# Capsule routing: three row gathers under way, remainders on GpSimd, empty slots skipped, the table behind the rows

## What was changed

- Three gathers are under way instead of two, and `split_rest` moves from VectorE (by block) to GpSimd (by tile): the loop waits for the gather three back, issues the next one, then subtracts in the tile that has landed.
- An empty slot now gets an index beyond the table; the gather's bounds check leaves the row out. GpSimd clears the destination first.
- All 20 table pieces are issued after the last row.
- Of the parameters 330 KB are loaded; `wT` and the spread bias are made on TensorE and copied by ScalarE.
- A new list gives the order of the stages on all engines; group 0 stands further ahead of group 1 in it.

```diff
-EARLY_PIECES = 4
-ROWS_UNDER_WAY = 2
-PARAMS = {"w": K * D, "wT": K * D, "bias_all": K * D, "bias_rows": D, "bias_col": K, "row0": D}
+EARLY_PIECES = 0
+ROWS_UNDER_WAY = 3
+PARAMS = {"w": K * D, "bias_rows": D, "bias_col": K}
+ROW_PARAMS = {"bias": K * D, "row0": D}
...
 ORDER_TEXT = """
...
         def _(pool):
+            nc.gpsimd.memset(exact[:, 0:TILES, 0, :], 0.0).then_inc(rows_cleared, 1)
             pool.wait_ge(newest_index_ready, 1)
...
+            nc.gpsimd.memset(exact[:, TILES:, 0, :], 0.0).then_inc(rows_cleared, 1)
+            pool.wait_ge(rows_cleared, 2)
             pool.wait_ge(index_ready, 1)
-            for n in range(GROUPS * TILES):
+            for n in range(GROUPS * TILES + ROWS_UNDER_WAY):
                 g, t = divmod(n, TILES)
-                if n >= ROWS_UNDER_WAY:
-
-                    before = n - ROWS_UNDER_WAY
+                before = n - ROWS_UNDER_WAY
+                if before >= 0:
                     pool.wait_ge(rows_landed[before % (ROWS_UNDER_WAY + 1)], 16 * (before // (ROWS_UNDER_WAY + 1) + 1))
-                nc.gpsimd.indirect_dma_start(
-                    out=exact[:, n, 0, :], out_offset=None, in_=table,
-                    in_offset=bass.IndirectOffsetOnAxis(ap=index[:, g, t:t + 1], axis=0)
-                ).then_inc(rows_landed[n % (ROWS_UNDER_WAY + 1)], 16)
+                if n < GROUPS * TILES:
+                    nc.gpsimd.indirect_dma_start(
+                        out=exact[:, n, 0, :], out_offset=None, in_=table,
+                        in_offset=bass.IndirectOffsetOnAxis(ap=index[:, g, t:t + 1], axis=0), bounds_check=ITEMS - 1, oob_is_err=False
+                    ).then_inc(rows_landed[n % (ROWS_UNDER_WAY + 1)], 16)
+                if before >= 0:
+                    nc.gpsimd.tensor_tensor(exact[:, before, 1, :], exact[:, before, 0, :], high_half(exact[:, before, 0, :]),
+                                            ALU.subtract).then_inc(rest_ready, 1)
...
-            nc.vector.tensor_scalar_min(index[:, :, :].rearrange("p g t -> p (g t)"), index_ps, float(ITEMS - 1)).then_inc(index_ready, 1)
+            then(nc.vector.tensor_scalar(outside[:, :], index_ps, 0.5, OUTSIDE, ALU.is_lt, ALU.mult))
+            nc.vector.scalar_tensor_tensor(index[:, :, :].rearrange("p g t -> p (g t)"), index_ps, float(ITEMS - 1), outside[:, :],
+                                           ALU.min, ALU.add).then_inc(index_ready, 1)
...
-                if stage == "split_rest":
-                    b, here = g * BLOCKS + i, tiles_of(g, i)
-                    wait_rows(dve, tiles_to(g, i))
-                    nc.vector.tensor_tensor(exact[:, here, 1, :], exact[:, here, 0, :], high_half(exact[:, here, 0, :]), ALU.subtract
-                                            ).then_inc(rest_ready, 1)
-                elif stage == "split_low":
-
-                    b, here = g * BLOCKS + i, tiles_of(g, i)
-                    dve.wait_ge(rest_ready, b + 1)
+                if stage == "split_low":
+
+                    here = tiles_of(g, i)
+                    dve.wait_ge(rest_ready, tiles_to(g, i))
...
+            for k in range(K):
+                here = slice(k * D, (k + 1) * D)
+                last = nc.tensor.transpose(logits_ps[0][:, here], w[:, here], ident)
+            last.then_inc(w_turned, 1)
+            pe.wait_ge(ones_ready, 1)
+            mm(logits_ps[1][:, :], ones_row[:, :], bias_row, True, True).then_inc(bias_spread_over, 1)
+            pe.wait_ge(w_turn_copied, 1)
```

More of the change, by code:

```diff
@@ L53 @@
 GONE = -32768.0
+OUTSIDE = 2.0 ** 20
 FAR = -2.0 ** 33
@@ L101 @@
 ORDER_TEXT = """
[L102 to L126, removed]
@@ L127 @@
-score:0.6 final_copy:1.2 score:1.0 score_copy:0.6 score:1.1 score_copy:1.0 score:1.2 score_copy:1.1 score:1.3
-score_copy:1.2 score:1.4 score_copy:1.3 score:1.5 score_copy:1.4 score:1.6 score_copy:1.5 score_copy:1.6
+newest:0.0 masked_first:0.0 newest_copy:0.0 share_bias:0.0 split_low:0.0 turn:0.0 turn_copy_even:0.0 first:0.0
+turn_copy_odd:0.0 masked_first:1.0 share_bias:1.0 split_low:0.1 turn:0.1 turn_copy_even:0.1 first:0.1
+turn_copy_odd:0.1 split_low:0.2 turn:0.2 turn_copy_even:0.2 first:0.2 turn_copy_odd:0.2 split_low:0.3 first:0.3
@@ new lines @@
+turn:0.3 turn_copy_even:0.3 first:0.4 sum:0.0 capsules:0.0 split_low:0.4 turn:0.4 high:0.0 turn_copy_odd:0.4 mid:0.0
+low:0.0 spread_bias:0.0 square:0.0 turn_back:0.0 log:0.0 one_plus:0.0 back_copy:0.0 length:0.0 project:0.0
+denominator:0.0 inverse:0.0 factor:0.0 spread_factor:0.0 add_parts:0.0 masked_sum:0.0 split_low:1.0 scale:0.0 turn:1.0
+peak:0.0 shift:0.0 turn_copy_even:1.0 first:1.0 exp:0.0 turn_copy_odd:1.0 total:0.0 invert:0.0 coefs:0.0 coef_low:0.0
+routes:0.0 shares:0.0 share_bias:0.1 sum:0.1 split_low:1.1 capsules:0.1 turn:1.1 high:0.1 mid:0.1 turn_copy_even:1.1
@@ new lines @@
+first:1.1 turn_copy_odd:1.1 square:0.1 spread_bias:0.1 low:0.1 log:0.1 one_plus:0.1 turn_back:0.1 length:0.1
+denominator:0.1 back_copy:0.1 inverse:0.1 factor:0.1 project:0.1 spread_factor:0.1 masked_sum:0.1 split_low:1.2
+add_parts:0.1 turn:1.2 scale:0.1 turn_copy_even:1.2 first:1.2 turn_copy_odd:1.2 accumulate:0.1 split_low:1.3 peak:0.1
+first:1.3 shift:0.1 turn:1.3 exp:0.1 total:0.1 turn_copy_even:1.3 invert:0.1 first:1.4 coefs:0.1 sum:1.0 capsules:1.0
+split_low:1.4 coef_low:0.1 turn:1.4 high:1.0 shares:0.1 mid:1.0 routes:0.1 low:1.0 square:1.0 turn_copy_odd:1.4
@@ new lines @@
+turn_back:1.0 log:1.0 one_plus:1.0 sum:0.2 spread_bias:1.0 back_copy:1.0 length:1.0 project:1.0 denominator:1.0
+inverse:1.0 factor:1.0 spread_factor:1.0 add_parts:1.0 masked_sum:1.0 share_bias:0.2 scale:1.0 capsules:0.2 peak:1.0
+shift:1.0 exp:1.0 square:0.2 total:1.0 invert:1.0 log:0.2 coefs:1.0 length:0.2 coef_low:1.0 match:0.2 routes:1.0
+shares:1.0 one_plus:0.2 denominator:0.2 inverse:0.2 factor:0.2 attend:0.2 share_bias:1.1 sum:1.1 capsules:1.1
+match_sum:0.2 high:1.1 mid:1.1 low:1.1 square:1.1 least:0.2 turn_back:1.1 spread_bias:1.1 log:1.1 one_plus:1.1
@@ new lines @@
+back_copy:1.1 length:1.1 project:1.1 attention:0.2 denominator:1.1 inverse:1.1 factor:1.1 gain:0.2 spread_factor:1.1
+add_parts:1.1 masked_sum:1.1 final:0.2 scale:1.1 accumulate:1.1 final_copy:0.2 score:0.0 peak:1.1 shift:1.1 exp:1.1
+score:0.1 score_copy:0.0 total:1.1 invert:1.1 score:0.2 coefs:1.1 score_copy:0.1 coef_low:1.1 routes:1.1 shares:1.1
+score_copy:0.2 share_bias:1.2 sum:1.2 capsules:1.2 score:0.3 square:1.2 match:1.2 log:1.2 score:0.4 one_plus:1.2
+length:1.2 score_copy:0.3 denominator:1.2 inverse:1.2 factor:1.2 score:0.5 score_copy:0.4 attend:1.2 match_sum:1.2
@@ L129 @@
+score_copy:0.5 score:0.6 least:1.2 attention:1.2 score_copy:0.6 gain:1.2 final:1.2 final_copy:1.2 score:1.0 score:1.1
+score_copy:1.0 score:1.2 score_copy:1.1 score:1.3 score_copy:1.2 score:1.4 score_copy:1.3 score:1.5 score_copy:1.4
+score:1.6 score_copy:1.5 score_copy:1.6
 """
@@ L135, in schedule, with capsule_routing @@
     return [(stage, int(g), int(j)) for stage, g, j in entries]
-def capsule_routing(nc, seq_in, table, tableT, params_in, consts_in, out):
+def capsule_routing(nc, seq_in, table, tableT, params_in, row_params_in, consts_in, out):
     USERS, SEQ = seq_in.shape
@@ L143, in capsule_routing @@
     PARAM, PARAM_COLS = columns(PARAMS)
+    ROW_PARAM, ROW_PARAM_COLS = columns(ROW_PARAMS)
     CONST, CONST_COLS = columns(constant_columns(USERS))
@@ L171, in capsule_routing @@
         consts = sb("consts", [P, CONST_COLS])
-        w, wT, bias_all, bias_rows, bias_col, row0 = (params[:, PARAM[n]] for n in PARAMS)
+        w, bias_rows, bias_col = (params[:, PARAM[n]] for n in PARAMS)
+        row_params = sb("row_params", [1, ROW_PARAM_COLS])
+        bias_row, row0 = (row_params[:, ROW_PARAM[n]] for n in ROW_PARAMS)
+        wT = sb("wT", [P, K * D])
+        ones_row = sb("ones_row", [1, P])
         ident, same_user, user_of, minus_own, spread, list_user = (consts[:, CONST[n]] for n in constant_columns(USERS))
@@ L202, in capsule_routing @@
         index = sb("index", [P, GROUPS, TILES], I32)
+        outside = sb("outside", [P, GROUPS * TILES])
         weight = sb("weight", [P, GROUPS, GROUP_USERS])
@@ L250, in capsule_routing @@
         ones = sb("ones", [P, P])
+        bias_all = sb("bias_all", [P, K * D])
         full_item = sb("full_item", [P, PART_SEQ])
@@ L311, in capsule_routing @@
         ident16_ready = sem("ident16_ready")
+        ones_ready, w_turned, w_turn_copied = sem("ones_ready"), sem("w_turned"), sem("w_turn_copied")
+        bias_spread_over, full_bias_ready = sem("bias_spread_over"), sem("full_bias_ready")
         gram_ready, grams_copied = sem("gram_ready"), sem("grams_copied")
@@ L320, in capsule_routing @@
         masked_coef_ready = sem("masked_coef_ready")
+        rows_cleared = sem("rows_cleared")
         rest_ready, low_ready = sem("rest_ready"), sem("low_ready")
@@ L438, in _ @@
                 sp.dma_start(seq[part * USERS:(part + 1) * USERS, :], seq_in[:, at:at + PART_SEQ]).then_inc(seq_landed, 16)
```

(30 more changed lines are left out.)

## The program it belongs to

```python
# 512 users, SEQ 200, 12500 items, HIDDEN 128, K 4, ITERS 3
item_emb = lut[seq]                      # ids beyond the table are clamped to its last row
u = (item_emb @ s_w + s_b).reshape(b, s, K, HIDDEN).transpose(0, 2, 1, 3)
capsule_b = zeros(b, K, s)
for _ in range(ITERS):
    capsule_b = where(seq == 0, -10000.0, capsule_b)
    c = softmax(capsule_b, axis=1)
    sv = einsum('bks,bksd->bkd', c, u)
    v = squash(sv)
    capsule_b = capsule_b + einsum('bksd,bkd->bks', u, v)
att = einsum('bd,bkd->bk', lut[seq[:, -1]], v)
final = einsum('bk,bkd->bd', softmax(att), v)
score = final @ emb_table.T
```

## The kernel as it stood

| | |
|---|---|
| time, median of 3 runs | 127.66 us (127.39 to 127.89) |
| profiled execution | 128.04 us; span 126.4 us on the slowest core, 123.7 to 126.4 us over the cores |
| busy: PE, DVE, POOL, ACT | 71.5, 48.1, 32.0, 27.1 us |
| chain of waits: largest shares | PE 30%, issue 20%, DMA 17%, DVE 15%, POOL 5% |
| row gathers on GpSimd | 32, 961 ns each, 30.8 us |
| VectorE `split_rest`, `split_low` | 5.8 us, 5.9 us (10 each) |
| parameters, table piece | 898.0 KB in 6.9 us; 312.5 KB each, 8.0 us |

### Profiler output for the unedited kernel

One profiled execution on the slowest core, in us unless ns is written; L12 is line 12 of the kernel. 1 busy time (PEld: TensorE's weight loads), 2 busy tenths in 40 slices (PEclk: granted clock), 3 DMA queues, 4 the chain that ended last, 5 costly groups with the idle time before them and its releaser, 6 DMA issues.

```text
span 126.4 us, 2559 instructions; the slowest of 8 cores (123.7 to 126.4 us)
## 1 busy us (share of the span) xinstructions
PE 71.5 (57%) x860; PEld 47.1 (37%) x860; DVE 48.1 (38%) x181; ACT 27.1 (21%) x85; POOL 32.0 (25%) x37
## 2 busy tenths in 40 slices
PE   0003910079704557860535798998893599999400
PEld 0003810066504334750532474886581552222000
DVE  1475400231304425606623166587646622303100
ACT  4121320011100204010110124302413333652200
POOL 0032421555555655554556200000000000000000
PEclk9999995555555555555555555555555555999975
DMA  0194782111111111211110158999960001369990
GB/s 14 26 262 118 168 194 106 42 42 38 35 36 42 36 27 40 47 42 44 42 40 27 42 135 151 239 274 295 314 231 0 8 0 73 145 219 224 188 176 11
DMA packets 6418, 13.24 MB, mean 105 GB/s; under 512 B 1264, under 2 KB 3056, under 8 KB 6400
## 3 DMA queue, kind: packets, MB, share of 16 engines
q1 hardware_dynamic: 5056, 9.65, 29.1%
q0 software_dynamic: 1056, 2.13, 6.8%
q10 hardware_dynamic: 288, 1.23, 3.8%
HBM read 9.81 MB, written 3.20 MB: 103 GB/s over the span
## 4 chain that ended last, share of the span: by engine, by line
PE 30%; issue 20%; DMA 17%; DVE 15%; POOL 5%; another core or an unknown queue 3%; ACT 2%; DVEq 1%; SPq 0%; POOLq 0%; ACTq 0%
DMA exact<-in_table,index 15%; PE turned L906 10%; PE sums_bank L906 7%; PE capsules_bank L906 6%; POOL exact L475 5%; PE logits_ps L906 4%; PE turned L966 3%; DMA seq<-in_seq 2%; DVE exact L700 1%; DVE step_logits L761 1%; DVE top L658 1%; DVE keys L660 1%; DVE outst L818 1%; DVE exact L706 1%
## 5 line engine op out<-in xcount | busy, mean ns | idle before, releaser
L475 POOL DMA_INDIRECT exact<-in_table,index x32 | 30.8, 961 | 32.3 <-DMA exact<-in_table,index 16.9
L966 PE MATMUL turned<-ident,exact 128*128 128x128 bf16 x96 | 12.1, 308 | 15.6 <-DVE exact L706 15.3
L966 PEld LDWEIGHTS turned<-ident,exact 128*128 128x128 bf16 x96 | 9.3, 139 | 20.4 <-issue 20.3
L700 DVE TENSOR_TENSOR exact<-exact 128x512 f32<-128x512 f32 (+1 forms) x10 | 5.8, 584 | 23.5 <-DMA exact<-in_table,index 23.5
L906 PE MATMUL turned<-tableT_sb,final 128*32 128x448 f32 (+1 forms) x112 | 14.2, 630 | 0.5 <-issue 0.2
L534 ACT COPY partsT<-turned 128x384 f32<-128x384 f32 x8 | 3.8, 479 | 38.6 <-PE turned L966 38.6
L906 PE MATMUL sums_bank<-even_coef,exact 128*128 128x2 bf16 (+1 forms) x92 | 5.4, 183 | 8.2 <-DVE exact L706 6.6
L906 PE MATMUL sums_bank<-coef_parts,exact 128*128 128x16 f16 x192 | 6.4, 174 | 5.3 <-issue 3.3
L906 PEld LDWEIGHTS sums_bank<-even_coef,exact 128*128 128x128 bf16 (+1 forms) x92 | 5.2, 127 | 9.0 <-issue 9.0
L906 PEld LDWEIGHTS sums_bank<-coef_parts,exact 128*128 128x128 bf16 x192 | 5.8, 104 | 6.8 <-issue 6.7
L714 DVE COPY partsT<-turned 128x384 f32<-128x384 f32 x8 | 4.4, 554 | 8.4 <-PE turned L966 4.6
(11 more groups left out here) (114 smaller groups left out, 92.3 us busy)
## 6 DMA issues: line engine op xcount, KB each, us to landing
tableT_sb<-in_tableT SPq DMA_DIRECT2D x20, 312.5 KB, 8.0
scores<-outst SPq DMA_DIRECT2D x12, 224.0 KB, 4.1
params<-in_params ACTq DMA_DIRECT2D x1, 898.0 KB, 6.9
exact<-in_table,index POOLq DMA_INDIRECT x32
scores<-outst SPq DMA_DIRECT2D x2, 218.5 KB, 4.7
consts<-in_consts ACTq DMA_DIRECT2D x1, 306.0 KB, 2.9
seq<-in_seq SPq DMA_DIRECT2D x2, 25.0 KB, 2.6
newest<-in_table,newest_index POOLq DMA_INDIRECT x1, 5.5
```

Source lines behind the costliest of these rows:

```text
L475: nc.gpsimd.indirect_dma_start(out=exact[:, n, 0, :], out_offset=None, in_=table, in_offset=bass.IndirectOffsetOnAxis(ap=index[:, g, t:t + ...
L700: nc.vector.tensor_tensor(exact[:, here, 1, :], exact[:, here, 0, :], high_half(exact[:, here, 0, :]), ALU.subtract).then_inc(rest_ready, 1)
L966: last = nc.tensor.transpose(dst[:, j * P:(j + 1) * P], part(g * TILES + pair * PAIR + j // X_PARTS, j % X_PARTS), ident16[:, :])
```

## Timing with the edit

New time over old: 0.959, so faster.

122.24 us (median of 5 runs, 121.9 to 123.93) against 127.66: 0.959 of the time before, 95% interval 0.9557 to 0.9623, or 5.4 us less.

What follows compares the result with a forecast made beforehand. The prediction took the row gathers to bound 12 to 72 us. With the last gather 6.6 us earlier, 2 us off for held-up remainders and the later chain unchanged, it put the time 4.7 us lower at 123.0 us, between 116.5 and 128.8.

Steps and rivals of the forecast that it cites:

- Early congestion: First row gathers, from 12.00 us: a landing of 7.65 us shares the DMA engines with early table pieces and 898 KB of parameters.
- The gathers of before, misread: GpSimd before the change: third gather only at 21.65 us, then 29 further gathers to 70.00, 1.67 us each.
- The forecast of the last gather: Row gathers on GpSimd: at 1.65 us each the last goes out near 63.4 instead of 70.0, 6.6 us earlier.
- GpSimd sets the pace, 1.5 to 1.8 us a tile: Row gathers: only GpSimd's own work is left, a gather of 0.94 us, a gap of 0.27 us and the remainder.
- The third gather takes away the landing waits: Row gathers on GpSimd: a third gather under way should remove the wait and restart ahead of every second gather.
- The transfer of empty slots does not set the pace: Row gathers: the empty slots shorten the transfer, which then no longer sets the pace; no size given.
- Two microseconds off for remainders held up beside VectorE's routing: Remainders on GpSimd: held up beside VectorE's routing work, for which 2 us are taken off the gain.
- The table lands near 95, ahead of scores that begin at 99: Table behind the rows: 6.25 MB in 27 us, ending near 95, before scores that move from 103.35 to about 99.
- the chain behind the rows: Work after the row gathers: it keeps its length.
- The sum: Whole kernel: the time falls by 4.7 us to 123.0 us; faster by over 0.5% was given 0.70.

## Afterwards

### Why the prediction was right in its sum, and which steps missed

The time came out at 122.24 us where 123.0 was forecast. The main cause of the gain is that the rows arrive earlier: on core 4 the last gather goes out at 64.02 us instead of 69.72, and 4.7 of these 5.7 us are made before the fourth gather, where the first landings had held GpSimd up. Two parts of the change each bring most of that: the table behind the rows with nothing else changed (0.9717 of the time before, last gather at 65.95), and all the rest with four table pieces still ahead (0.9693, 66.18). Together they bring 0.959, so their gains overlap. When the rows did not end earlier (two gathers under way, last one at 69.79), nothing was gained.

- **Early congestion.** The prediction said that a gather came late because its predecessors' rows shared the DMA engines with early table pieces and parameters. Right: the kernel before with nothing changed but the table behind the rows took 123.34 us, 4.15 us less than the 127.49 measured beside it; the whole change brought 5.4 us. Its fourth gather on core 4 went out at 16.82 instead of 20.91. It is not the only way to that gain: the kernel after with four table pieces ahead took 124.04 us, and there the third gather did not wait for a landing (14.89, before 17.66). The parameters are not what mattered in the kernel before: it kept its 898 KB in the run with the table moved. The Trainium skill's page "DMA: Bandwidth & Descriptors", section "Queues, rings and completion order", has each DMA engine take turns between the queues that have work; the late first rows agree with it (the fourth gather at 18.39 with the pieces ahead, 16.21 without).
- **The gathers of before, misread.** The prediction took the gather at 21.65 for the third and counted 29 more at 1.67 us each. On that core, the slowest, it was the fourth; the third had already waited and gone out:

```profile
17.81 0.94 POOL L475 DMA_INDIRECT exact<-in_table,index  x1 [3.63 <-DMA exact<-in_table,index]
```

So two landings held up the start, and the 28 gathers behind them took 1.73 us each. The forecast of the last gather did not use this figure.
- **GpSimd sets the pace, 1.5 to 1.8 us a tile.** Right: from 12.27 to 64.02 the 31 steps took 1.67 us each on core 4, 1.64 on core 2, where the last gather was due at 63.4 and went out at 63.24. The terms differ a little: a gather takes 1.00 us, not 0.94, some take 1.25 to 1.51, and the remainder 0.41. With the remainder taken off GpSimd the period fell to 1.36 us. Behind the fourth gather the pace on core 4 is 1.71 us against 1.74 before, so the remainders fill nearly all the time that the landing waits had taken. The Trainium skill's page "GPSIMD Engine Reference", section 3, has GpSimd at 1.96 times VectorE's time for a two-input instruction of 2048 elements; at 128 elements the traces show 0.41 us against 0.29 for another two-input instruction on VectorE, a ratio of 1.4.
- **The third gather takes away the landing waits.** Right, and needed: with two under way and all else as after, the time was 127.53 us, equal to before. So with two, the remainders on GpSimd and the rest cost as much as the late table brings by itself: the pace behind the fourth gather was 1.87 us.
- **The transfer of empty slots does not set the pace.** Right: with all of them gathered, 0.56 MB more, the last gather of core 4 went out at 63.76 and the core took 119.9 us, against 64.02 and 119.7.
- **Two microseconds off for remainders held up beside VectorE's routing.** The hold-up is there, but it is another one. The remainders took about 0.41 us while gathers were going out, but for one of 0.51 on core 4. It is gathers that grew: the eight of core 4 that took 1.25 or 1.51 us instead of 1.00 are the eight that began while VectorE ran the split's second subtraction, 3.5 us in all. No run moved the two apart. This already lies in the 1.67 us a step, so the 2 us are not a further loss: the last gather was 5.7 us earlier there, not 6.6 less 2.
- **The table lands near 95, ahead of scores that begin at 99.** The first half is right (93.0 on core 4, 26 us for 6.25 MB), the second wrong. TensorE ran out of other work at 89.2 us and idled 4.18 us until the table was there, some 3.4 us longer than the 0.74 us that the final capsule alone cost it on cores 2 and 3. On five further cores the idle time that the table ended was 1.4 to 3.6 us. The prediction passed over the new list: it took the chain behind the rows as unchanged, while the list puts group 0's scores ahead of group 1's last step. With the old list the scores began at 97.03, with no wait for the table, and the time was 123.24 us.
- **The sum.** The scores began 7.0 us earlier on core 4, not some 4.7, and the part from there to the end grew from 24.1 to 26.4 us. What is left, 4.7 us there, is the forecast; that the misses offset each other so nearly is luck.

Not settled are the size of the list's share (0.9636 with the old list against 0.959, with intervals that overlap) and, in the run with the table pieces still ahead, how much each of the third gather, the smaller parameters and the list brings.

### What to carry to other kernels

Before adding depth to a chain of gathers, look at what else the DMA engines carry while its first links land: here one constant, a bulk load moved behind the rows, was worth 4.15 us by itself. Measure each part of a change alone and left out: the same move was worth only 1.0% once the rest was there (0.9693 against 0.959). Work moved onto the engine that issues the gathers sets a new pace: with three gathers under way it just replaced the old waits (1.71 us against 1.74), with two it did not fit (1.87), and without it the pace was 1.36. A new order of work needs its own check against the load that it makes wait: the scores on core 4 were ready some 3.4 us before their table.

### What the runs showed that was not expected

- With the remainder off GpSimd, so that its gathers go out back to back (period 1.36 us), TensorE hardly moved on one die and was undisturbed on the other. Its idle times of over 0.55 us that end in "issue" summed to 17.4 to 27.9 us on cores 0 to 3 between 12 and 72 us, and to nothing on cores 4 to 7; the cores took 139 to 144 and 111 us. Before the change the same sum was 0.7 to 4.6 us and nothing, after it 1.6 to 4.4 and nothing. On core 1 the last such idle time ended at 54.83 and the last gather began at 55.52. The traces show no releaser; that the gathers cause it is not shown, and no run tried it.
- VectorE's second subtraction of the split and GpSimd's next gather start together, and that gather is a long one. The last remainder of a block releases VectorE, and 0.05 us later GpSimd begins its next gather. VectorE's, then GpSimd's line on core 4 after:

```profile
22.53 0.69 DVE L727 TENSOR_TENSOR exact<-exact 128x512 f32<-128x512 f32 x1 [7.61 <-POOL exact L494]
22.58 1.51 POOL L489 DMA_INDIRECT exact<-in_table,index  x1 [0.16 <-issue]
```

Of the 32 gathers there six such took 1.51 us, beside a subtraction of 0.69 us, and two 1.25, beside one of 0.43; the other 24 took 1.00 to 1.02. No run moved the two apart, so the cause rests on these times alone, but 3.0 us of the rows' time before the last gather lie here.
- A gather that must wait for a landing costs more than the landing: GpSimd started 0.72 us after it where the kernel before had its table moved, and 0.16 us after the remainder where the rows had already landed. The chain on core 4 of that kernel:

```profile
11.96 2.73 DMA exact<-in_table,index
...
14.73 0.72 issue
15.45 2.84 DMA exact<-in_table,index
```

- Leaving out rows by the bounds check shortened nothing on GpSimd: 1.00 us a gather with 1.57 MB and with 2.13 MB moved.
